# Norm, transposes and part of the logits of the second feed-forward inside the delta rule's last rounds, and the first transfers in order of use

### What is the reference?

```
x = L0_attn_a_x                                   # (8, 256, 256) float32
x = x + attention(layernorm(x), ...)              # 16 heads
x = x + ffn(layernorm(x), ...)
x = x + delta_rule(layernorm(x), ...)             # gated delta rule, 16 value heads, conv, w_out
x = x + ffn(layernorm(x), ...)                    # the same weights as the first ffn
return x

def layernorm(x):                                 # eps = 1e-5
    return (x - mean(x)) / sqrt(var(x) + eps)

def ffn(x, gate_w, w_gate, w_up, w_down, shgate_w, shw_gate, shw_up, shw_down):
    xf = x.reshape(-1, 256)
    logits = einsum('td,ed->te', xf, gate_w)      # 8 experts
    weights, indices = top_k(softmax(logits), 2)  # weights normalised to sum 1
    h = silu(einsum('td,edh->teh', xf, w_gate)) * einsum('td,edh->teh', xf, w_up)   # H = 176
    out = einsum('teh,ehd,te->td', h, w_down, combine(weights, indices))
    sh = (silu(xf @ shw_gate) * (xf @ shw_up)) @ shw_down                            # HS = 352
    return out + sigmoid(xf @ shgate_w)[:, None] * sh
```

### Which lines change?

At the start the transfers are issued in the order first pair of x, identity and head mask, attention weights, two small constants, the rest of x, the other constants; each group has a semaphore of its own, and every engine waits for a group only where it first uses it. The first norm runs ahead of the wait for the weights.

For the second feed-forward, statistics of the first 14 tiles are taken in tail rounds 1 and 2 (counted from 0), their norm is finished and applied in round 2 (VectorE and ScalarE each seven tiles), and in round 3 four of the eight turns and three of the eight logits run, in PSUM banks 2 and 3. The last pair of tiles gets a short statistics chain of its own after the delta rule. To make room, normed and turned x of the second feed-forward move to memory that the closing rounds no longer use (so its buffers get an index `rep`), and its weights of the last expert product are loaded after the delta rule, with a semaphore of their own. In the diff the renaming by `rep` is left out.

```diff
@@ -628,11 +640,18 @@
         def attn_all_dve(dve, steps):
-            nc.vector.memset(v.rearrange("p t h n -> p (t h n)"), 0.0)
+            prep_norm(dve, steps, 0, 0)
+            dve.wait_ge(c_first, 2 * 16)
+            dve.wait_ge(w_attn, 8 * 16)
...
             ins.then_inc(bank_clear, 1)
-            prep_norm(dve, steps, 0, 0)
+            nc.vector.memset(v.rearrange("p t h n -> p (t h n)"), 0.0)
+            nc.vector.tensor_copy(identb[:, :], ident[:, :])
+            dve.wait_ge(c_in, 2 * 16)
+            nc.vector.tensor_copy(selG[:, :, :], pick[:, 0:NV].unsqueeze(2).to_broadcast([96, NV, P])).then_inc(consts, 1)
+            dve.wait_ge(astep, 1)
+            steps.link(nc.vector.tensor_scalar(negA[:, :], negA[:, :], -1.0, None, ALU.mult))
...
@@ -701,6 +720,8 @@
         def attn_all_act(act):
             prep_copy(act, 0, FBANK)
+            act.wait_ge(c_in, 2 * 16)
+            nc.scalar.activation(negA[:, :], negA[:, :], ACT.Exp).then_inc(astep, 1)
...
@@ -743,6 +764,7 @@
         HT, YB = (5, 6), (4, 7)
+        TURN, AHEAD = (TA, (2, 3)), 4
...
@@ -754,30 +776,32 @@
-        def stats_dve(dve, steps, rep):
...
-            for i in range(NTILE - TT, NTILE):
+        def stats_dve(dve, steps, rep, lo, hi, part, taken):
...
+            for i in range(taken, hi):
                 ins = nc.vector.bn_stats(st6[:, i, :], x[:, i, :])
-            steps.link(ins)
...
-            nc.vector.scalar_tensor_tensor(nmr, mu, -1.0, rs, ALU.mult, ALU.mult).then_inc(ln_done, 1)
-            dve.wait_ge(ln_done, rep + 1)
...
+            if taken < hi:
+                steps.link(ins)
+            st, mu_, var_, dmu_, rs_, nmr_ = (z[:, lo:hi, :] for z in (st6, mu, var, dmu, rs, nmr))
...
@@ -1051,11 +1075,13 @@
         def ffn_layer_pe(pe, rep, w):
             wgu, wsgu, wde, wds = w
-            for b in range(NBATCH):
+            for b in range(0 if rep == 0 else AHEAD, NBATCH):
...
             logits_pe(pe, rep, NBATCH - 1)
+            if rep:
+                pe.wait_ge(w_ffn2, 3 * 16)
@@ -1066,6 +1092,8 @@
             pe.wait_ge(tei_done, rep + 1)
+            if rep:
+                pe.wait_ge(w_ffn3, 16)
@@ -1083,12 +1111,17 @@
         def ffn_layer_dve(dve, steps, rep):
...
             nc.vector.memset(cnt[1][:, 0:E, :], 0.0)
-            nc.vector.memset(eh[:, :, HID:], 0.0)
-            stats_dve(dve, steps, rep)
-            for b in range(NBATCH):
-                apply_dve(dve, b)
-                if b % 2 == 1 and b >= 3:
-                    turned_dve(dve, rep, b - 2)
+            nc.vector.memset(eh[rep][:, :, HID:], 0.0)
+            if rep == 0:
+                stats_dve(dve, steps, rep, 0, NTILE, 1, NTILE - TT)
+                for b in range(NBATCH):
+                    apply_dve(dve, rep, b)
+                    if b % 2 == 1 and b >= 3:
+                        turned_dve(dve, rep, b - 2)
+            else:
+                stats_dve(dve, steps, rep, NTILE - TT, NTILE, 3, NTILE - TT)
+                apply_dve(dve, rep, NBATCH - 1)
+                turned_dve(dve, rep, NBATCH - 3)
@@ -1114,11 +1147,15 @@
         def ffn_layer_act(act, rep):
-            act.wait_ge(ln_done, rep + 1)
-            for b in range(NBATCH):
-                apply_act(act, b)
-                if b % 2 == 0 and b >= 2:
-                    turned_act(act, rep, b - 2)
+            act.wait_ge(ln_done, 2 * rep + 1)
+            if rep == 0:
+                for b in range(NBATCH):
+                    apply_act(act, rep, b)
+                    if b % 2 == 0 and b >= 2:
+                        turned_act(act, rep, b - 2)
+            else:
+                turned_act(act, rep, AHEAD)
+                apply_act(act, rep, NBATCH - 1)
...
@@ -1807,6 +1844,9 @@
                 w0_pe(pe, r, p)
+            closing = not stage1 and p == PAIRS - 1
+            if closing:
+                turn_all_pe(pe, 1, 0)
@@ -1857,6 +1897,11 @@
                 chunk_out_pe(pe, r, p, 1, out)
+            if closing:
+                pe.wait_ge(z_sb, 2 * NPAIR)
+                for b in range(1, AHEAD):
+                    turn_all_pe(pe, 1, b)
+                    logits_pe(pe, 1, b - 1)
@@ -1890,6 +1935,10 @@
                 w0_dve(dve, r, p)
+            if not stage1 and p == 1:
+                early_stats_dve(dve, 1, 0, 6)
+            if not stage1 and p == 2:
+                stats_dve(dve, steps, 1, 0, NTILE - TT, 2, NTILE - TT)
@@ -1901,6 +1950,12 @@
                 qs_dve(dve, r, p)
+            if not stage1 and p == 1:
+                early_stats_dve(dve, 1, 6, NTILE - TT)
+            if not stage1 and p == 2:
+                dve.wait_ge(y_out, 32 * 2 * NBATCH)
+                for b in range(NBATCH - 1):
+                    apply_dve(dve, 1, b)
@@ -1923,8 +1978,13 @@
                 merge_dve(dve, r, p, 1, 0)
+            closing = not stage1 and p == PAIRS - 1
+            if closing:
+                turned_dve(dve, 1, 1)
...
                 root_x_dve(dve, steps, r)
+            if closing:
+                turned_dve(dve, 1, 3)
@@ -1964,6 +2024,9 @@
                 w1_act(act, r)
+            closing = not stage1 and p == PAIRS - 1
+            if closing:
+                turned_act(act, 1, 0)
@@ -1984,6 +2047,8 @@
                 squares_x_act(act, r, 1)
+            if closing:
+                turned_act(act, 1, 2)
@@ -1999,6 +2064,11 @@
                 nx_act(act, r, 1, 1)
+            if not stage1 and p == 2:
+                act.wait_ge(y_out, 32 * 2 * NBATCH)
+                act.wait_ge(ln_done, 2)
+                for b in range(NBATCH - 1):
+                    apply_act(act, 1, b)
@@ -2085,8 +2155,6 @@
                         combine_dve(dve, steps, 0, b)
-                if kind == "tail" and p in (1, 2):
-                    early_stats_dve(dve, 1, 5 * p - 5, 5 * p)
         def gdn_act(act, g, par, kind):
@@ -2148,7 +2216,6 @@
                 gdn_dve(dve, steps, g, g % 2, kind)
-            early_stats_dve(dve, 1, 10, 14)
@@ -2190,12 +2257,16 @@
         def _(sp):
...
             sp.dma_start(x[:, 0:TT, :], xin[:, 0:TT, :]).then_inc(x_in, 16)
-            for name, dst in (("ident", ident[:, :]), ("upto", upto[:, :]), ("pick", pick[:, :]),
-                              ("desc", desc[:, :, :]), ("qmask", qmask[:, :]), ("normw", normw[:, :]), ("rtc", rtc[:, :]), ("ids", ids[:, :]), ("A_log", negA[:, :]), ("dt_bias", dtb[:, :])):
+            for name, dst in (("ident", ident[:, :]), ("qmask", qmask[:, :])):
+                sp.dma_start(dst, io[name]).then_inc(c_first, 16)
+            for name, dst in (("bq", bq), ("wq", wq), ("wk", wk), ("bk", bk), ("wv", wv), ("bv", bv), ("bo", bo), ("wo", wo)):
+                sp.dma_start(dst, io[name]).then_inc(w_attn, 16)
+            for name, dst in (("pick", pick[:, :]), ("A_log", negA[:, :])):
                 sp.dma_start(dst, io[name]).then_inc(c_in, 16)
-            for name, dst in (("wq", wq), ("wk", wk), ("wv", wv), ("bq", bq), ("bk", bk), ("bv", bv), ("bo", bo), ("wo", wo)):
-                sp.dma_start(dst, io[name]).then_inc(w_attn, 16)
-            sp.dma_start(x[:, TT:, :], xin[:, TT:, :]).then_inc(x_in, 16)
+            sp.dma_start(x[:, TT:, :], xin[:, TT:, :]).then_inc(x_rest, 16)
+            for name, dst in (("upto", upto[:, :]), ("desc", desc[:, :, :]), ("normw", normw[:, :]), ("rtc", rtc[:, :]), ("ids", ids[:, :]),
+                              ("dt_bias", dtb[:, :])):
+                sp.dma_start(dst, io[name]).then_inc(c_rest, 16)
@@ -2206,8 +2277,10 @@
             sp.wait_ge(up_done, NK * NBATCH)
-            for name, dst in (("wgu", ffnw[1][0]), ("wsg", ffnw[1][1]), ("wde", ffnw[1][2]), ("wsd", ffnw[1][3])):
+            for name, dst in (("wsg", ffnw[1][1]), ("wsd", ffnw[1][3]), ("wgu", ffnw[1][0])):
                 sp.dma_start(dst, io[name]).then_inc(w_ffn2, 16)
+            sp.wait_ge(x_done, 3 * NBATCH)
+            sp.dma_start(ffnw[1][2], io["wde"]).then_inc(w_ffn3, 16)
@@ -2219,7 +2292,7 @@
         def _(pool):
             pool.wait_ge(w_attn, 8 * 16)
-            pool.wait_ge(x_in, 32)
+            pool.wait_ge(x_in, 16)
...
@@ -2244,28 +2317,23 @@
         def _(pe):
-            pe.wait_ge(consts, 1)
+            pe.wait_ge(c_first, 2 * 16)
...
             attn_all_pe(pe)
+            pe.wait_ge(consts, 1)
+            pe.wait_ge(c_rest, 6 * 16)
...
             gdn_all_pe(pe)
-            pe.wait_ge(x_done, 3 * NBATCH)
-            pe.wait_ge(w_ffn2, 4 * 16)
...
         def _(dve):
...
             nc.vector.memset(parts[:, :, :], 0.0)
-            dve.wait_ge(c_in, 10 * 16)
-            nc.vector.tensor_copy(identb[:, :], ident[:, :])
-            nc.vector.tensor_copy(selG[:, :, :], pick[:, 0:NV].unsqueeze(2).to_broadcast([96, NV, P])).then_inc(consts, 1)
-            dve.wait_ge(astep, 1)
-            steps.link(nc.vector.tensor_scalar(negA[:, :], negA[:, :], -1.0, None, ALU.mult))
-            dve.wait_ge(x_in, 32)
-            dve.wait_ge(w_attn, 8 * 16)
```

(86 more changed lines are left out.)

30 lines of the change are left out of this document (11 added, 19 removed).

### What did one profiled run look like?

One profiled execution on the slowest core, in us unless ns is written; L12 is line 12 of the kernel. 1 busy time (PEld: TensorE's weight loads), 2 busy tenths in 40 slices (PEclk: granted clock), 3 DMA queues, 4 the chain that ended last, 5 costly groups with the idle time before them and its releaser, 6 DMA issues. The chain is left out here.

```text
span 1922.0 us, 37266 instructions
## 1 busy us (share of the span) xinstructions
PE 1702.6 (89%) x10900; PEld 1428.7 (74%) x10900; DVE 1285.5 (67%) x3780; ACT 916.3 (48%) x3071; POOL 953.0 (50%) x2159
## 2 busy tenths in 40 slices
PE   2898979996658999999999999999999998879994
PEld 1666658775447888888887888888888876768773
DVE  3787754233786888878877878888878873334334
ACT  1777741232536456456555555555555542321231
POOL 1666623332175575566466466457457455104332
PEclk9999979998688999999999999999999998869997
DMA  9600001333011111211211211211211111301334
GB/s 267 200 0 0 1 1 50 103 102 137 3 26 28 29 39 46 42 39 32 45 37 33 45 37 32 45 37 36 50 26 39 48 30 48 139 1 61 99 110 166
DMA packets 147832, 110.97 MB, mean 58 GB/s; under 512 B 109184, under 2 KB 129024, under 8 KB 146880
## 3 DMA queue, kind: packets, MB, share of 16 engines
q1 hardware_dynamic: 140832, 90.13, 17.6%
q0 software_dynamic: 6816, 18.65, 2.7%
HBM read 79.61 MB, written 34.26 MB: 59 GB/s over the span
## 5 line engine op out<-in xcount | busy, mean ns | idle before, releaser
L1358 DVE SCALAR_TENSOR_TENSOR arena<-bank,convw,arena 128x255 f32<-128x255 f32 (+2 forms) x768 | 328.1, 476 | 14.4 <-ACT arena L1348 5.2
L1334 PE MATMUL bank<-xT,big 128*128 128x256 f32 x1024 | 247.4, 387 | 3.3 <-issue 2.2
L1618 POOL TENSOR_TENSOR arena<-arena 128x126 f32<-128x126 f32 (+22 forms) x496 | 177.5, 358 | 79.8 <-DMA arena<-in_eye 44.4
L1334 PEld LDWEIGHTS bank<-xT,big 128*128 128x128 f32 x1024 | 191.8, 194 | 27.0 <-issue 2.6
L1620 POOL TENSOR_TENSOR arena<-arena 128x126 f32<-128x126 f32 (+22 forms) x496 | 184.2, 371 | 38.8
L1348 ACT ACTIVATE arena<-bank,convw 128x256 f32<-128x256 f32 x256 | 105.5, 467 | 166.4 <-PE bank L1334 166.3
L724 POOL TENSOR_TENSOR arena<-arena,rsums 128x512 f32<-128x512 f32 x128 | 130.7, 1042 | 90.8 <-DVE rsums L551 90.8
L1764 POOL TENSOR_TENSOR arena<-arena,small 128x1024 f32<-128x1024 f32 x32 | 60.9, 1902 | 211.3 <-DVE small L1756 210.2
L1036 POOL DMA_INDIRECT ys_rows<-arena,dsti x78 | 75.3, 966 | 145.2 <-ACT arena L1044 141.3
L665 ACT ACTIVATE arena<-bank,negmax 128x256 f32<-128x256 f32 x256 | 117.8, 472 | 54.4 <-DVE negmax L545 53.6
L1500 PE MATMUL bank<-big,xT 128*128 128x256 f32 x512 | 126.1, 389 | 0.0
(11 more groups left out here) (318 smaller groups left out, 4304.8 us busy)
## 6 DMA issues: line engine op xcount, KB each, us to landing
wout<-in_wout SPq DMA_DIRECT2D x32, 512.0 KB, 4.2
arena<-xs_rows SPq DMA_DIRECT2D x26, 385.5 KB, 3.3
arena<-ys_rows SPq DMA_DIRECT2D x16, 512.0 KB, 7.2
arena<-u_blocks SPq DMA_DIRECT2D x32, 256.0 KB, 3.8
xs_rows<-in_zero SPq DMA_DIRECT2D x1, 5011.5 KB, 47.8
arena<-in_wde SPq DMA_DIRECT2D x2, 2048.0 KB, 17.6
big<-in_wqkv SPq DMA_DIRECT2D x1, 4096.0 KB, 20.9
u_blocks<-arena SPq DMA_DIRECT2D x128, 32.0 KB, 1.7
```

The costliest lines, as they stand in the source:

```text
L1334: ins = nc.tensor.matmul(b[:, j, :], wqkv[:, k, w0 + j * P:w0 + (j + 1) * P], xT2[:, par, k, :], start=(k == 0), stop=(k == KD - 1))
L1358: ins = nc.vector.scalar_tensor_tensor(y[:, j, back:], b[:, j, 0:T - back], convw[:, 2 * p + s, 2 * e + j, TAPS - 1 - back:TAPS - back], y ...
L1618: psteps.link(nc.gpsimd.tensor_tensor(t, Yb[:, 0:nt, k:k + 1].to_broadcast([P, nt, w]), Ub[:, k, k + 1:].unsqueeze(1).to_broadcast([P, nt, ...
```

### What were the times without the change?

| what | value |
| --- | --- |
| time, median of three runs | 1922.87 us |
| the profiled execution's own time | 1923.8 us |
| its span | 1922.0 us |
| TensorE busy | 1702.6 us (89%) |
| VectorE / ScalarE / GpSimd busy | 1285.5 / 916.3 / 953.0 us |
| mean granted TensorE clock | 0.945 of full |
| granted clock, 1570 to 1590 us | 1.00 |
| granted clock, 1690 to 1710 and 1710 to 1750 us | 0.68 and 0.69 |
| landing of the first 256 KB of x / of wo, from issue | 2.8 / 3.8 us |

### What was predicted before the run?

TensorE was taken to stand idle or do movable work at the start and the hand-over to the second feed-forward: 1922.9 - 16.5 - 14.5 - 1.5, about 1890.5 us, range 1884 to 1898.

### Did it help?

New time over old: 0.984, so faster.

The changed kernel takes 1891.14 us (median of four runs, 1890.37 to 1894.52) against 1922.67 us before (four runs, 1921.79 to 1922.98): a ratio of 0.984, 95% interval 0.9823 to 0.9857. The profiled execution took 1890.85 us, its span is 1889.0 us. It was forecast at 1890.5 us.

The account below looks back on a forecast made before the run.

Parts of the forecast that it names:

- The start: First norm needs only the first 256 KB of x, attention weights issued sooner; everything behind shifts by about 16.5 us.
- The hand-over: Between delta rule and second feed-forward, only one turn and the last logits remain; shared expert starts 14.5 us sooner.
- 1.5 for the clock: At the hand-over, a shorter pause may keep the clock up and give another 1 to 2 us.
- three more turns and three logits run during the last tile pair's norm: At the hand-over, this work runs beside the norm, part of the shared expert's start 14.5 us sooner.
- costs nothing: Work moved into the walk rounds is free: VectorE idles 4.31 and 5.27 us, TensorE waits some 8 us.
- The counter-scenario: Some 12 us of inserted work on the walk's path, clock low through shared expert: about 1932 us; slower given 0.02.

Follow-up runs that it names:

- the kernel that leaves the turns behind: The changed kernel with ScalarE's copies ahead of its wait and all turns and logits back behind the delta rule, early norm kept; 1895.38 us, ratio 0.9852.
- the kernel before with its pause filled: The kernel before, plus 40 unused identity transposes in the 6.6 us pause between delta rule and first turn; 1921.04 us, ratio 0.9992.

### Why was the prediction right?

The kernel became 31.5 us faster (1922.67 to 1891.14 us), forecast at 32.4 (1922.9 to 1890.5). The main cause is that TensorE's two long waits became short: its first work comes at 10.42 us instead of 26.14, and from the last add to x to the shared expert it takes 14.4 us instead of 26.5. The two are independent, as far as the scatter tells. With the new start alone the kernel took 1909.85 us, 13.6 less than before; with the new hand-over alone 1906.54, 16.9 less; together that is 30.6 of 31.5 us, each of the two known to about 3 us.

**The start, forecast 16.5 us, measured 13.6.** The mechanism was right: the first norm needs the first 256 KB of x, and VectorE started on it at 3.55 us instead of waiting until 20.12 for all of x. The size was off: the forecast shifted everything behind norm and weights as it stood, and two steps that it left out came to lie on the path. Norm and weights were there at about 9.3 us, as forecast, but TensorE then waits 0.8 us for two small products of VectorE with the head mask, and the first transposes came at 10.42 us, 15.7 us earlier than before. In the kernel before, ScalarE loaded its table at 0.73 us, beside the transfers; now it does so behind the first transposes, at 11.59, and the 1.28 us lie on the path. The Trainium skill ("ScalarE: Activation LUTs", section "What ACT_TABLE_LOAD costs") gives about 1283 ns for one, and the trace agrees. Mask products and table load make 2.1 of the 2.9 us that are missing. At the first feed-forward's first turn the gain was 13.1 us (261.0 against 274.1), in the run with the new start alone 14.4.

The rest of the difference can't be put down to the start. In the changed kernel the second set of products of q and k took 3.78 us where it had taken 2.00, and the first scores 2.09 where they had taken 1.15. But the kernel that leaves the turns behind, with the same start, took 1.99 and 1.15 for them, and the kernel before with its pause filled, with the old start, had slow scores and transposes a little later (2.01 and 1.85 us against 1.15 and 1.10). Nearly twice the time looks like the lower of TensorE's two levels (1.2 and 2.4 GHz), yet the profile gives the granted clock as 1.00 from 10 to 30 us, so the cause is not shown.

**The hand-over, forecast 14.5 us and 1.5 for the clock, measured 16.9.** From the last add to the shared expert, 26.5 us became 14.4, 12.1 and not 14.5 less. The step that failed is "three more turns and three logits run during the last tile pair's norm": ScalarE's copy of the first of those turns stands behind its wait for that very norm, so TensorE did two turns and one logits step and then stood still for 4.38 us. With the copy put ahead of the wait the stretch was 12.4 us, close to the 12.2 of the prediction.

What made up for it was forecast only as "costs nothing", so the close sum is in part luck: the turns and logits in the last round shortened the closing rounds. From the 29th norm of the delta rule's output to the last add, the four kernels that have them took 89.6 to 90.9 us, the four without 92.2 to 94.8; the means, 90.4 and 93.7, are 3.3 us apart. The moved work fills pauses of TensorE (2.58 us are left of 7.56 us ahead of the transposes of the delta rule's last output), and the walk's last product behind the first moved turn took 1.99 us in all four, against 2.58 before and 3.56 in the run that left the turns behind.

**What in the hand-over counts.** With the new start in both, the kernel with the old hand-over took 1909.85 us, the one with statistics and norm of 14 tiles early and ScalarE's copies ahead of its wait, but all turns and logits still behind the delta rule, 1895.38, and with the turns moved as well 1890.33. So some 14.5 of 19.5 us come from the early norm. In the traces 14.0 us of it lie between last add and shared expert, about half of them the wait and half the clock: TensorE no longer waits 6.6 us before the first turn, and without that pause most of the turns and logits ran at the high level, all eight of each in 12.7 us instead of 20.1. The two runs last named differ by 5.05 us in the medians, but 3.2 us of their two traces' difference are a fall of the clock in the delta rule's loop (next paragraph), and the stretches from the 29th norm on differ by 1.8 us, so the share of the moved turns is put at 2 to 5 us and not known better.

**The loop, not forecast.** 3.5 us of the 33.0 between the two profiled executions come from one pass of the loop near 1017 us, where the granted clock fell to 0.86 over 25 us before and stayed at 1.00 after. The change has nothing in that place, and of the four kernels with both the new start and the early norm, two profiled executions had the fall and two had not, with the same code there; but the four without one of the two all had it, so that the change has no part in it is not shown. The runs of one kernel scatter by about as much (1890.37 to 1894.52). How often the fall came in the runs behind the medians is not known, so what it adds to the 31.5 us is open.

**The counter-scenario** was that the inserted work lies on the walk's path and the clock stays low through the shared expert. It did not come. VectorE's statistics and norm of the 14 tiles stayed inside pauses: in the round that has the norm it still idled 0.61 and 2.68 us ahead of its two steps of the walk (before 4.93 and 5.69), in the last round 3.04 and 5.27. From the shared expert to the end it took 191.8 us, before 192.7.

### What carries over to other kernels?

Where one stage hands all its rows to the next, do the next stage's norm for the rows that are ready while the last ones are worked on; here that, more than the moving of TensorE's own work, took the wait away. When work is moved ahead of a wait, look on every engine at which instruction the wait stands in front of: one copy behind a wait for something it did not need cost 2 us. Add up the waits that a first transfer really needs, engine by engine, and look also at what an engine does once at its start (a table load), since what was hidden behind transfers can end up on the path.

### What did the hardware show that was not expected?

TensorE's clock can fall while it works without a break. With the old hand-over's pause filled by transposes, turns and logits began at 0.64 and 0.96 us and went to 1.09 and 1.72 with a busy time of 2.00 us in a window of 2 us, no transfer running. The kernel that left the turns behind had the high level for 8 us of the same work and then lost it too (the last logits took 1.71 us each). In the first feed-forward of the kernel before the same work ran at half clock throughout (stretch, its length, TensorE's busy time, clock):

```profile
274.00:294.00 20.00, 19.92 (x96) 0.50 0.00 1
```

On the other hand 28 idle transposes in a pause of 3.5 us kept the high level for the logits behind it (1.06 instead of 1.88 us). The Trainium skill ("TensorE: Matmul & The Clock Gate", section "What's actually happening") puts the level down to how busy the engine has been recently; the second finding agrees, the first is not covered by busy time as the profile counts it. In all three cases the work was turns and nine-column logits; whether that matters, and when the level changes within such work, was not settled by these runs.
